# The first gate/up product runs beside the rounding of the weights, and the attention weights are cast behind it

**Trace summary.** The page is one execution under the profiler, slowest core; times in us unless marked ns, Lnnn a source line. Parts: engine busy times, 40 slices in busy tenths (PEclk is TensorE's granted clock), DMA queues, the critical chain, the costliest instruction groups (busy, mean ns, idle before and its releaser), DMA issues.

```text
span 3569.5 us, 42344 instructions; the slowest of 8 cores (3556.7 to 3569.5 us)
## 1 busy us (share of the span) xinstructions
PE 3129.7 (88%) x14342; PEld 1409.4 (39%) x14342; DVE 2242.7 (63%) x3143; ACT 1038.8 (29%) x1206; POOL 620.8 (17%) x549
## 2 busy tenths in 40 slices
PE   0006879899999999999999999999999999999498
PEld 0002334344444444444444444444444444444243
DVE  3674438846775677747675677556774777558733
ACT  3651105402350234212440244112430235024220
POOL 0001203400340014100330033000420034003400
PEclk9999989999999999999999999999999999999799
DMA  7856934454537363556436363646355543745222
GB/s 244 270 203 216 296 117 143 101 183 136 160 124 195 130 196 121 134 172 176 141 112 199 115 194 121 162 143 189 130 147 178 138 152 124 195 147 158 82 85 77
DMA packets 479170, 562.73 MB, mean 158 GB/s; under 512 B 376048, under 2 KB 376048, under 8 KB 473840
## 3 DMA queue, kind: packets, MB, share of 16 engines
q1 hardware_dynamic: 478960, 560.02, 52.3%
HBM read 398.48 MB, written 69.21 MB: 131 GB/s over the span
## 4 chain that ended last, share of the span: by engine, by line
PE 80%; DVE 8%; DMA 4%; issue 3%; ACT 2%; POOL 1%; SPq 1%; another core or an unknown queue 0%; DVEq 0%; ACTq 0%; POOLq 0%
PE psA L912 45%; PE psA L928 23%; PE psA L961 9%; DMA wch<-Wffn 3%; PE psA L978 3%; ACT wch L461 1%; DVE qf L579 1%; DVE hbuf L790 1%; DVE red L553 1%; DVE hbuf L777 1%; DVE qb L717 1%; DMA hqT<-hbuf 0%; SPq L277 0%; DVE st L598 0%; DVE eb L703 0%
## 5 line engine op out<-in xcount | busy, mean ns | idle before, releaser
L912 PE MATMUL psA<-ring,xqT 128*128 128x512 fp8e4 x8192 | 1781.9, 380 | 108.0 <-DMA ring<-scr_f 71.3
L912 PEld LDWEIGHTS psA<-ring,xqT 128*128 128x128 f16 x8192 | 803.0, 98 | 1084.1 <-issue 125.8
L928 PE MATMUL psA<-ring,hqT 128*128 128x512 fp8e4 x4096 | 893.6, 381 | 15.2 <-DMA hqT<-hbuf 8.0
L497 ACT ACTIVATE gate<-psA,gsc 128x512 f32<-128x512 f32 x512 | 347.1, 687 | 1622.1 <-PE psA L912 1497.9
L790 DVE SCALAR_TENSOR_TENSOR hbuf<-psA,usc,gate 128x512 f16<-128x512 f32 x512 | 380.4, 747 | 502.4 <-PE psA L912 436.2
L928 PEld LDWEIGHTS psA<-ring,hqT 128*128 128x128 f16 x4096 | 401.9, 98 | 504.7 <-issue 27.0
L961 PE MATMUL psA<-lrp,ring 128*128 128x512 bf16 x1536 | 334.5, 380 | 25.8 <-DVE lrp L653 25.8
L380 POOL TENSOR_SCALAR ve<-mv 128x4 f32<-128x4 f32 x24 | 14.4, 599 | 1851.3 <-DVE mv L603 1851.3
L818 DVE SCALAR_TENSOR_TENSOR xs<-psA,dsc,xs 128x1024 f32<-128x1024 f32 x64 | 80.6, 1282 | 343.8 <-DMA xs<-x 208.6
L796 DVE TENSOR_REDUCE hm<-hbuf 128x1 f32<-128x1024 f16 x192 | 234.3, 1220 | 20.1 <-DVE hbuf L790 0.5
L961 PEld LDWEIGHTS psA<-lrp,ring 128*128 128x128 bf16 x1536 | 150.6, 98 | 208.5 <-issue 28.5
(11 more groups left out here) (83 smaller groups left out, 2188.6 us busy)
## 6 DMA issues: line engine op xcount, KB each, us to landing
ring<-scr_f SPq DMA_DIRECT2D x384, 512.0 KB, 5.0
ring<-scr_a SPq DMA_DIRECT2D x128, 512.0 KB, 4.2
wch<-Wffn SPq DMA_DIRECT2D x24, 2048.0 KB, 15.1
xs<-x SPq DMA_DIRECT2D x15, 2048.0 KB, 9.4
scr_x<-xs SPq DMA_DIRECT2D x15, 2048.0 KB, 9.0
xs<-scr_x SPq DMA_DIRECT2D x14, 2048.0 KB, 9.1
atf<-Watt SPq DMA_DIRECT2D x16, 1024.0 KB, 10.5
out<-xs SPq DMA_DIRECT2D x8, 2048.0 KB, 8.6
```

The lines of the kernel that those rows point to most:

```text
L497: e.activation(gate[n % 4][:], psum(2 * (n % 4), IW), ACT.Silu, scale=gsc[f][:, sub:sub + 1]).then_inc(ac.tick(("gate", f, t, n)), 1)
L912: mm = e.matmul(psum(b + j, IW), ap2(xqT, ct * TT + sub * P, P), bass.AP(ring8[s], ct * IW, [[UB, P], [1, IW]]), start=(ct == 0), stop=(ct ...
L928: mm = e.matmul(psum(2 * sub + cw, 512), ap2(hqT, (k * NJ + j) * TT + sub * P, P), bass.AP(ring8[s], j * C + cw * 512, [[UB, P], [1, 512]] ...
```

**Starting point.**

| | before |
|---|---|
| time, median of 3 runs (lowest, highest) | 3567.7 us (3564.87, 3888.66) |
| time of the profiled execution | 3571.07 us |
| its span, slowest core (range of the cores) | 3569.5 us (3556.7 to 3569.5) |
| TensorE (PE) busy | 3129.7 us, 88% |
| VectorE (DVE) busy | 2242.7 us, 63% |
| ScalarE (ACT) busy | 1038.8 us, 29% |
| GpSimd (POOL) busy | 620.8 us, 17% |
| load of a float weight chunk (2048 KB), issue to landing | 15.1 us median of 24 |
| load of an attention chunk (1024 KB) for the cast | 10.5 us median of 16 |
| load of a unit of rounded weights (512 KB) | 5.0 us median of 384 |

**Reference program.**

```python
def _weight_quant(w):
    scale = 1.0 / clip(mean(abs(w)), 1e-05)          # one mean over the whole matrix
    return clip(round(w * scale), -1.0, 1.0) / scale
def _act_quant(x):
    scale = 127.0 / clip(max(abs(x), axis=-1), 1e-05)
    return clip(round(x * scale), -128.0, 127.0) / scale
def _bitlinear(x, w):                                # w_gate, w_up: 4096 x 1024, w_down: 1024 x 4096
    return einsum('bsi,oi->bso', _act_quant(x), _weight_quant(w))
def ffn(x):
    return _bitlinear(silu(_bitlinear(x, w_gate)) * _bitlinear(x, w_up), w_down)

x = x + 0.5 * ffn(layernorm(x))
x = x + attn(layernorm(x))      # token shift and mixing, k, v, sigmoid(r) products, wkv scan, Wo
x = x + 0.5 * ffn(layernorm(x))
```

**Modification.** The layer norm of the first tile moves ahead of the weight work, with buffers of its own. The first gate/up product starts when the gate weight and the first two up chunks are rounded; the remaining up chunks are rounded within it (`prep_rest` on VectorE, `prep_side` on ScalarE), the down weight is loaded, summed and rounded within it too, at the steps in `SUM_AT`, `MEAN_AT` and `ROUND_AT`. The ring has 5 slots until the first down product is loaded, and 11 from there. The loads and stores of the attention weights' casts move from SyncE's queue within the product to ScalarE's queue behind it. The input tile is loaded a second time for the first residual.

```diff
+    NW0 = 5
+    SUM_AT = (10, 12, 13)
+    MEAN_AT = 14
+    ROUND_AT = (15, 17, 19, 21, 22, 24, 25, 26)
+    SUM_BANK = (0, 1, 6)
...
+        N0 = 2 * NIW + ND
+        def slot(n):
+            return n % NW0 if n < N0 else (5, 6, 7, 8, 9, 10, 4, 0, 1, 2, 3)[(n - N0) % NW]
+        def before(n):
+            if n < N0:
+                return n - NW0
+            return N0 - NW0 + n - N0 - (NW - NW0) if n < N0 + NW else n - NW
...
 # SyncE
+                if ph == "dn0" and t == 0 and k == 0:
+                    e.wait_ge(dv.sem, dv.val(("t1", 23)))
+                    e.dma_start(xs[:], x_rows(x_in, 0)).then_inc(x_ld.tick(("d1", 0), 16), 16)
...
-                if ph == "gu0" and t == 0:
-                    if k == 0:
-                        cast_load(0)
-                        cast_load(1)
-                    cast_store(k)
-                    if k + 2 < 16:
-                        cast_load(k + 2)
...
+            for m in range(7):
+                chunk(m)
+            e.wait_ge(dv.sem, dv.val(("xread", 0, 0)))
+            chunk(7)
+            for m in range(16):
+                if m < 8:
+                    e.wait_ge(dv.sem, dv.val(("t1", m)))
+                    chunk(m + 8)
+                ternary_store(m)
+                if m == 0:
+                    turn_xq(0, 0, xq0)
+                if 9 <= m <= 11:
+                    unit_load(2 * (m - 9))
+                    if m < 11:
+                        unit_load(2 * (m - 9) + 1)
+            for n in range(NW0, 2 * NIW + ND):
+                if n >= 12 and n < 12 + ND:
+                    ternary_store(n + 4)
+                unit_load(n)
+            e.wait_ge(dv.sem, dv.val("prep"))
+            for n in range(N0, len(units)):
+                unit_load(n)
...
 # ScalarE
+            def down_chunk(m):
+                e.wait_ge(dv.sem, dv.val(("t1", m - 8)))
+                e.dma_start(wch[m % 8], wf_in[m, :, :]).then_inc(ch_in[m % 8].tick(m, 16), 16)
+            for m in range(8, 11):
+                scaled(m)
+            down_chunk(16)
+            def prep_side(n):
+                if n < 7:
+                    down_chunk(17 + n)
+                if n < 5:
+                    scaled(11 + n)
+                if 8 <= n < 13:
+                    abs_sum(8 + n)
+                if n in ROUND_AT:
+                    scaled(16 + ROUND_AT.index(n))
...
                 if r < NT:
-                    gu(0, r, wkv_side if r >= 1 else None)
+                    gu(0, r, wkv_side if r >= 1 else prep_side)
...
+                if r == 0:
+                    e.wait_ge(dv.sem, dv.val(("t1", 23)))
+                    cast_load(0)
+                    cast_load(1)
+                    for a in range(16):
+                        cast_store(a)
+                        if a + 2 < 16:
+                            cast_load(a + 2)
+                    for i in range(2):
+                        e.wait_ge(at_st[i].sem, at_st[i].val(14 + i))
...
 # VectorE
+            def prep_rest():
+                for m in range(10, 16):
+                    ternary(m)
+                    yield
+                for n in range(6, NST):
+                    if n in SUM_AT:
+                        abs_sum(21 + SUM_AT.index(n))
+                    if n == MEAN_AT:
+                        weight_mean(2)
+                    if n in ROUND_AT:
+                        ternary(16 + ROUND_AT.index(n))
+                    yield
+                for i in range(2):
+                    e.wait_ge(q8_st[i].sem, q8_st[i].val(22 + i))
+                e.memset(prepd[:], 0.0).then_inc(dv.tick("prep"), 1)
...
-            ln_quant(0, 0)
+            ln_quant(0, 0, cen0, xq0)
+            for nb in range(1, 8, 2):
+                abs_sum(nb)
+            weight_mean(0)
+            for m in range(8):
+                ternary(m)
+                if m in (3, 5, 7):
+                    abs_sum(m + 6)
+            abs_sum(15)
+            weight_mean(1)
...
+            for m in range(8, 10):
+                ternary(m)
...
-                    gu(0, r, iter(()) if r == 0 else wkv_paced(r - 1, SLOT_FIRST, 3) if r == 1
+                    gu(0, r, prep_rest() if r == 0 else wkv_paced(r - 1, SLOT_FIRST, 3) if r == 1
                        else wkv_paced(r - 1, SLOT_LATER, 2), 1)
...
 # TensorE, within gu
+                        if f == 0 and t == 0 and n == MEAN_AT + 1:
+                            bank(6)
+                            weight_sum(2)
+                            dv_out[6] = dv.val(("summed", 2))
```

More of the change, by code:

```diff
@@ L145, in build_pass @@
         wkd = sbt("wkd", [P, 1])
+        prepd = sbt("prepd", [P, 1])
         hs = sbt("hs", [P, NSUB])
@@ L158, in build_pass @@
         sctx.close()
+        sctx = contextlib.ExitStack()
+        atw = sb0("atw", [P, UB])
+        junk = sb0("junk", [P, UB], F16)
+        sctx.close()
         kvr_sb = [sbt(nm, [P, NCT, TT], F16) for nm in ("k_sb", "v_sb", "sr_sb")]
@@ L163, in build_pass, with sb1 @@
         sctx = contextlib.ExitStack()
[L164 to L172, removed]
+        ring = [sb0(f"ring{i}", [P, UB // 2], BF16) for i in range(NW0)]
+        gate = [sb0(f"gate{i}", [P, IW]) for i in range(4)]
+        lctx = contextlib.ExitStack()
+        cen0 = [lctx.enter_context(nc.sbuf_tensor(f"cen0{i}", [P, C], F32)) for i in range(NSUB)]
+        xq0 = [lctx.enter_context(nc.sbuf_tensor(f"xq0{i}", [P, C], F16)) for i in range(NSUB)]
+        lctx.close()
+        hbuf = sb0("hbuf", [P, NSUB, II], F16)
+        wctx = contextlib.ExitStack()
+        def sb1(name, shape, dt=F32):
+            return wctx.enter_context(nc.sbuf_tensor(name, shape, dt))
+        wch = [ap2(sb1(f"wch{i}", [P, UB]), 0, UB) for i in range(6)] + [ap2(atw, 0, UB), ap2(xs, 0, UB)]
+        qf = sb1("qf", [P, UB], F16)
+        q8 = [sb1(f"q8{i}", [P, UB], F8) for i in range(2)]
+        wctx.close()
+        hqT = sb0("hqT", [P, NIC, TT], F16)
+        ring += [sb0(f"ring{i}", [P, UB // 2], BF16) for i in range(NW0, NW)]
         ring8 = [r.bitcast(F8) for r in ring]
-        hbuf = sb0("hbuf", [P, NSUB, II], F16)
-        hqT = sb0("hqT", [P, NIC, TT], F16)
-        gate = [sb0(f"gate{i}", [P, IW]) for i in range(4)]
         xnT = sb0("xnT", [P, NCT, XW], BF16)
@@ L182, in build_pass @@
         wctx = contextlib.ExitStack()
-        def sb1(name, shape, dt=F32):
-            return wctx.enter_context(nc.sbuf_tensor(name, shape, dt))
         ob = sb1("ob", [P, TT + 1])
@@ L240, in chunk, with ternary_store, turn_xq @@
             def chunk(m):
[L241 to L248, removed]
+                e.dma_start(wch[m % 8], wf_in[m, :, :]).then_inc(ch_in[m % 8].tick(m, 16), 16)
+            def ternary_store(m):
                 e.wait_ge(dv.sem, dv.val(("tern", m)))
                 e.dma_start(scr_f[m, :, :], q8[m % 2][:]).then_inc(q8_st[m % 2].tick(m, 16), 16)
[L251 to L263, removed]
+            def turn_xq(f, t, src=xq):
                 for sub in range(NSUB):
                     e.wait_ge(dv.sem, dv.val(("xq", f, t, sub)))
-                    e.dma_start_transpose(ap3(xqT, sub * P, NCT, TT, P), xq[sub][:]
+                    e.dma_start_transpose(ap3(xqT, sub * P, NCT, TT, P), src[sub][:]
                                           ).then_inc(xqT_in[sub].tick((f, t), 16), 16)
@@ L348, in after, with progress, unit_load @@
                     e.dma_start(x_rows(out, t), xs[:]).then_inc(x_st.tick(("out", t), 16), 16)
[L351 to L356, removed]
+            used_up = [0]
+            def progress(n):
+                e.wait_ge(pe.sem, pe.val(("unit", n)))
+                while used_up[0] <= n:
+                    used_up[0] += 1
+                    after(*units[used_up[0] - 1])
+            def unit_load(n):
+                ph, t, k = units[n]
+                if before(n) >= 0:
+                    progress(before(n))
+                if t == 0 and ph in ("gu0", "dn0"):
+                    m = (k % 2) * 8 + k // 2 if ph == "gu0" else 16 + k
+                    e.wait_ge(q8_st[m % 2].sem, q8_st[m % 2].val(m))
                 if ph in ("kvr", "wo") and t == 0:
@@ L359, in sync_prog @@
                     e.wait_ge(at_st[a % 2].sem, at_st[a % 2].val(a))
-                dst = ring[n % NW] if ph in ("kvr", "wo") else ring8[n % NW]
-                e.dma_start(dst[:], unit_src(ph, k)).then_inc(w_in[n % NW].tick(n, 16), 16)
+                dst = ring[slot(n)] if ph in ("kvr", "wo") else ring8[slot(n)]
+                e.dma_start(dst[:], unit_src(ph, k)).then_inc(w_in[slot(n)].tick(n, 16), 16)
+            for m in range(7):
[20 more added lines that the diff above has]
+                unit_load(n)
             for n in range(len(units) - NW, len(units)):
@@ L390, in root, with cast @@
                 e.tensor_tensor(rstd[:], ry[:], rt[:], ALU.mult).then_inc(po.tick(("rstd", key)), 1)
-            root(("q", 0, 0))
-            for a in range(16):
+            def cast(a):
```

(100 more changed lines are left out.)

**Predicted.** TensorE's wait for prepared weights bounded the start: the first product would end 90 us earlier, casts delaying the attention norm's root would give part back, about 53 us are left, so 3514 us, range 3492 to 3533 us.

**Outcome.** New time over old: 1.0169, so slower.

| | before | after |
|---|---|---|
| time, median of 4 runs each (lowest, highest) | 3566.28 us (3563.36, 3888.66) | 3622.9 us (3620.82, 3635.18) |
| time of the profiled execution | 3571.07 us | 3635.18 us |
| its span, slowest core (range of the cores) | 3569.5 us (3556.7 to 3569.5) | 3633.5 us (3588.1 to 3633.5) |

The ratio is 1.0169, with a 95% interval of 1.014 to 1.0198. Ratios and the times of the experiments leave out executions in which one die ran disturbed.

A forecast was written before the change was run, and what follows sets the result against it.

The forecast's parts named there:

- The first product starts near 172 us: First gate/up product: after two rounded up chunks, the store and first unit loads, it starts near 172 us, 130 us earlier.
- It ends near 325 us, 90 us earlier: First product's end: 125 us of VectorE work plus about 25 us of waits, ending near 325 us rather than 415 us.
- The sum: First product's length: 64 us rounding 14 chunks, about 13 us summing, 125 us VectorE in all, about 25 us of waits.
- Sixteen casts at 6.5 us: Behind the first product: attention weights' casts, about 6.5 us each, end some 115 us after it, near 440 us.
- The casts hold the root of the attention norm back: GpSimd takes casts before the root; 18.6 us from root to attention product, starting near 459 us against 511.62 us.
- The way to slower: Down loads and rounding stretch the product to 360 us, transposes slow casts to 8.5 us; attention product near 523 us, 3579 us.
- Behind the attention product nothing changes: From the attention product's start to the kernel's end, the time was taken as unchanged, so about 53 us stay won.
- The reading of the old casts: In the kernel before, casts were said to run within the first product, 323.68 to 424.42 us, about 6.5 us each.
- the outcome that was given 0.81: Whole kernel: time within 2% of before, chance 0.81; faster by over 2% had 0.17, slower by over 2% 0.02.

**Why the prediction was wrong.**

The main cause of the slowdown: the attention weights' casts, now issued from ScalarE's queue behind the first product, run beside the four transposes that feed the first down product, which stand in SyncE's queue. A transpose lands after 48.1 us where it took 9.3 us (medians of four), TensorE waits 107.4 us for them where it waited 6.4 us, and the down product takes 182.6 us instead of 67.2 us, 115 us more. With the casts held back until the transposes had landed, and nothing else changed, the down product took 69.8 us, TensorE waited 3.9 us, and the time was 3571 us.

The account closes. From the end of the first product to the attention product it was 228.5 us instead of 96.8 us. Of the 131.7 us more, 115.4 us are in the down product: 101.0 us more waiting for the transposes, 9.1 us for a weight unit, and 5.3 us in the matmuls themselves, which ran at a mean granted clock of 0.66 instead of 0.92 (a mix of the two levels, 2.4 and 1.2 GHz) after waits of up to 49.6 us. Another 15.6 us lie ahead of the first down matmul: its transpose began 4 us behind the product's end, not 5 us ahead of it, and landed after 15.1 us. The 69.0 us by which the product ended earlier leave a loss of 62.7 us.

Point by point:

- *The first product starts near 172 us.* Right: 176.33 us.
- *It ends near 325 us, 90 us earlier.* Mis-sized: it ended at 345.8 us, 69 us earlier. TensorE waited three times for weight units within it, 35 us in all (57.7 us with the 22.7 us ahead of the first matmul). SyncE issued those units behind stores of rounded chunks, and from 170 to 260 us waited 57 us for their rounding. The sum had VectorE's work and the down loads, but not that the units stand in line behind the rounding.
- *Sixteen casts at 6.5 us, "with the first load and the transposes beside them", end near 440 us.* This is the step that failed. The transposes were counted as a few microseconds on top of the casts; that the two stretch each other was not in the sum. The casts took 11.2 us each and ended at 529 us. The transposes were stretched too, and TensorE waits for them.
- *The casts hold the root of the attention norm back, and the attention product starts near 459 us.* The down product, which the forecast left at no extra cost, became the longer path: the norm's statistics were ready only at 554.8 us, behind the last cast, and the attention product came at 574.34 us. The casts alone would have been late as well: with the 18.6 us from root to attention product they give some 548 us (an estimate from 529 us), behind the 511.62 us of the old kernel. The mechanism itself is real. Where the casts began behind the transposes, the root waited 56 us for GpSimd's last casts, which is why that kernel was level with the old one and not faster.
- *The way to slower* was named as casts slowed by the transposes to 8.5 us and a product that ends at 360 us, 3579 us. The pair that disturbs each other was named rightly, but only one side of it: the casts were slowed even more, to 11.2 us, and what set the time was the other side, the transposes slowed by the casts.
- *Behind the attention product nothing changes.* Right: from its start to the end it is 3059.2 us after and 3057.9 us before.

The reading of the old casts was a little off: the last of them began at 424.42 us, 10 us behind the end of the old product, beside the transposes. It did little harm there: few casts were left, all transfers stood in one queue, and a transpose landed after 9.3 us. That the time stayed within 2%, the outcome that was given 0.81, is luck: the sum had a gain of 1.5%, and a loss of 1.7% came.

Why do they slow each other? Two explanations were told apart. It is not the traffic as such: with the casts' transfers put between the transposes in SyncE's own queue, four casts and all four transposes passed in 44 us, a transpose landed after 10.5 us, and the kernel took 3556.7 us, 0.3% less than before the change (ratio 0.9966, 0.995 to 0.9981). It is two queues side by side, and the larger the pieces in the other queue, the worse: with loads cut from rows of 8 KB to 2 KB and stores from 4 KB to 2 KB, in more and smaller transfers, same queue and bytes, the wait for the transposes fell from 107.4 to 48.5 us and the one execution took 3581.0 us. This fits short packets of a transpose that take turns with long ones; that an engine does so packet by packet is what the Trainium skill states ("DMA: Bandwidth & Descriptors", section "Queues, rings and completion order") and was not looked at packet by packet here. The turns are not one packet each: from 350 to 500 us of the changed kernel SyncE's queue moved 17088 packets and ScalarE's 3307.

It is left open how much of the 69 us could be kept. In every run the casts stayed behind the product, and the attention product waited for them in one way or another.

**What to carry to other kernels.**

Before moving DMA issues to another engine's queue, look at what the first queue carries at that moment: in these runs a transpose that TensorE waited for took about five times as long beside bulk transfers of another queue. Putting both into one queue, or starting the bulk behind the transposes, each took the loss away. And when work leaves a place where it was hidden, price what it does to its new neighbours, not only how long it takes itself.

**What the runs showed of the hardware.**

- A transpose of 128x4096 f16 landed after 8.2 us with no casts beside it, 10.5 us with casts in the same queue, 30.5 us with casts in a second queue in rows of 2 KB, and 48.1 us with rows of 8 and 4 KB (medians of four on the slowest core, in one execution each; 39.2 to 59.9 us on the other seven cores of the last).
- The loss is on both sides: beside transposes a cast's load landed after 22.6 us; over the 16 loads the median was 10.5 us before the change, 10.1 us where the casts stood in the transposes' own queue, and 10.6 us where they began behind the transposes. From 350 to 500 us the engines moved 162 GB/s while packets were in flight all the time.
- The Trainium skill, "DMA: Bandwidth & Descriptors", section "Issuing engines are not separate DMA queues", says that issuing from several engines only saves the issuing engine's time. Where one queue carries transposes this case differs: with the casts' transfers issued from ScalarE the kernel took 3622.9 us, with the same bytes issued from SyncE, between the transposes, 3556.7 us.
